# Negated maxima enter the attention scores by a selector product instead of by transfers

**Trace summary.** The page is one execution under the profiler, slowest core; times in us unless marked ns, Lnnn a source line. Parts: engine busy times, 40 slices in busy tenths (PEclk is TensorE's granted clock), DMA queues, the critical chain, the costliest instruction groups (busy, mean ns, idle before and its releaser), DMA issues.

```text
span 90.5 us, 1873 instructions; the slowest of 8 cores (87.2 to 90.5 us)
## 1 busy us (share of the span) xinstructions
PE 79.4 (88%) x644; PEld 50.5 (56%) x644; DVE 67.5 (75%) x215; ACT 46.2 (51%) x110; POOL 26.0 (29%) x64
## 2 busy tenths in 40 slices
PE   5969999999998797999999929999999999899750
PEld 3728788996776585655563312443446454376530
DVE  4745499999998896859999928708989745568850
ACT  5033779554513508660675645517978799004210
POOL 7236285804027135440545020002020260006000
PEclk9999999999999999999999995559999999999995
DMA  1866899900000000000008500000000000000011
GB/s 44 134 170 95 215 251 288 369 27 0 0 0 0 11 0 0 0 0 0 4 8 195 134 24 0 4 0 0 4 7 0 2 2 7 0 0 0 0 58 58
DMA packets 3409, 4.78 MB, mean 53 GB/s; under 512 B 264, under 2 KB 2888, under 8 KB 3144
## 3 DMA queue, kind: packets, MB, share of 16 engines
q1 hardware_dynamic: 3400, 4.66, 19.7%
HBM read 3.58 MB, written 0.26 MB: 42 GB/s over the span
## 4 chain that ended last, share of the span: by engine, by line
PE 26%; DVE 23%; ACT 9%; DMA 5%; issue 4%; POOL 4%; SPq 3%; DVEq 0%; POOLq 0%
PE p_o L962 7%; DVE neg_max L1217 6%; DMA stack<-parts 5%; PE p_max L901 5%; ACT prob L591 4%; PE p_score L939 3%; SPq L363 2%; PE p_turn L916 2%; PE gen L875 2%; PE p_o L875 2%; DVE f_gh L1177 2%; ACT parts L495 1%; DVE gated L1085 1%; PE p_max L658 1%; DVE ln_stats L998 1%
## 5 line engine op out<-in xcount | busy, mean ns | idle before, releaser
L1217 DVE TENSOR_REDUCE neg_max<-p_max 128x2 f32<-128x512 f32 x32 | 20.6, 685 | 5.9 <-PE p_max L901 5.6
L591 ACT ACTIVATE prob<-p_score 128x512 f32<-128x512 f32 x22 | 12.3, 590 | 4.6 <-PE p_score L939 3.7
L901 PE MATMUL p_max<-stack 64*128 64x256 bf16 x64 | 12.1, 303 | 1.9 <-DMA stack<-parts 1.6
L425 POOL TENSOR_TENSOR ln_rstd<-ln_v,minus_half 128x2 f32<-128x2 f32 x8 | 5.7, 711 | 16.1 <-DVE ln_v L1008 10.9
L962 PE MATMUL p_o<-prob,v_ones 128*32 128x256 f32 x128 | 9.4, 416 | 0.1
L901 PEld LDWEIGHTS p_max<-stack 64*128 64x128 bf16 x64 | 3.8, 100 | 7.9 <-DVE neg_max L1217 3.5
L939 PE MATMUL p_score<-stack 64*128 64x256 bf16 x44 | 8.2, 301 | 0.0
L460 POOL CAST neg_hi<-neg_max 128x8 bf16<-128x8 f32 (+1 forms) x6 | 1.2, 192 | 23.8 <-DVE neg_max L1217 23.8
L591 ACT ACTIVATE prob<-gen 128x512 f32<-128x512 f32 x10 | 5.9, 590 | 2.5 <-PE p_score L939 1.9
L529 ACT ACTIVATE gated<-gated 128x256 f32<-128x256 f32 x14 | 5.8, 421 | 1.1 <-DVE gated L1058 0.2
L962 PEld LDWEIGHTS p_o<-prob,v_ones 128*32 128x32 f32 x128 | 3.5, 115 | 4.0 <-issue 1.7
(11 more groups left out here) (231 smaller groups left out, 180.1 us busy)
## 6 DMA issues: line engine op xcount, KB each, us to landing
select<-in_select SPq DMA_DIRECT2D x1, 1536.0 KB, 12.2
late<-in_late SPq DMA_DIRECT2D x1, 1062.5 KB, 8.5
stack<-parts SPq DMA_DIRECT2D x6, 128.0 KB, 2.6
early<-in_early SPq DMA_DIRECT2D x1, 257.5 KB, 4.1
x_in<-in_x SPq DMA_DIRECT2D x2, 128.0 KB, 3.6
values<-in_values SPq DMA_DIRECT2D x1, 256.0 KB, 4.7
out<-x SPq DMA_DIRECT2D x2, 128.0 KB, 1.9
masks<-in_masks SPq DMA_DIRECT2D x1, 128.0 KB, 3.2
```

What stands on the lines that cost most here:

```text
L425: pool.tensor_tensor(m["rstd"][:, :], m["v"][:, :], minus_half[:, :], ALU.pow).then_inc(s["rstd_done"].sem, 1)
L591: act.activation(prob[:, n % BATCH, :, :], p_score[head % 3][:, 0, :].rearrange("p (a t) -> p a t", a=2), ACT.Exp, scale=float(HD) ** -0.5 ...
L901: mm = pe.matmul(p_max[use % 2][:, 0, a * T:(a + 1) * T], q_stack[c][rows, p, a * P:(a + 1) * P], k_stack[c][rows, p, :], start=True, stop ...
L1217: dve.tensor_reduce(neg_max[:, at.c, :, half, n // 2], p_max[use % 2][:, 0, :].rearrange("p (a s) -> p a s", a=TILES), X, ALU.max, negate= ...
```

**Starting point.**

| | before |
|---|---|
| time, median of 3 runs | 92.14 us (91.91 to 92.22) |
| the profiled execution | 92.27 us |
| its span on the slowest core (7) | 90.5 us |
| spans of the eight cores | 87.2 to 90.5 us |
| busy: TensorE, VectorE, ScalarE, GpSimd | 79.4, 67.5, 46.2, 26.0 us |
| mean granted clock on core 7 | 0.951 |

**Reference program.**

```python
q = (x @ Wq.T + bq).reshape(B, T, H, D)
k = (x @ Wk.T + bk).reshape(B, T, H, D)
v = (x @ Wv.T + bv).reshape(B, T, H, D)
q = apply_rope(q)
k = apply_rope(k)
scores = jnp.einsum('bthd,bshd->bhts', q, k) / np.sqrt(D)
attn = jax.nn.softmax(scores, axis=-1)
out = jnp.einsum('bhts,bshd->bthd', attn, v).reshape(B, T, C)
return out @ Wo.T + bo
```

**Change tried.** The spare slots are no longer used. GpSimd writes the split maxima into one of two cleared 128-column tiles, so that the turned rows of a pair's even head lie in the lower and those of its odd head in the upper row half. A third matmul of 512 columns, with a constant selector of ones (`own`) as weights, adds them to each head's scores in PSUM. Groups are 4,4,4,4 and 6,4,4,2. The steps of all engines are put in another order, and there are fewer warming products (matmuls of zeros).

```diff
-GROUPS = [[(0, 4), (4, 4), (8, 8)], [(0, 8), (8, 4), (12, 4)]]
+GROUPS = [[(0, 4), (4, 4), (8, 4), (12, 4)], [(0, 6), (6, 4), (10, 4), (14, 2)]]
...
-    "sync": """x_load.0 x_load.1 shift0.0 place0.1 place1.1 place3.1 place4.1 place2.1 place5.1 shift1.0 shift2.0 shift0.1 shift1.1
-shift2.1 store.0 store.1""",
+    "sync": """x_load.0 x_load.1 place0.1 place1.1 place3.1 place4.1 place2.1 place5.1 store.0 store.1""",
...
 # tensor
-bv.1 max7.0 max8.0 stack3.0 max9.0 max10.0 score0.0 max11.0 shift1.0 max12.0 max13.0 score1.0 max14.0 score2.0 max15.0
-score3.0 max0.1 score4.0 score5.0 max1.1 max2.1 shift2.0 max3.1 max4.1 score6.0 score7.0 max5.1 av0.0 score8.0
+shift0.0 bv.1 max8.0 max9.0 stack3.0 max10.0 max11.0 score0.0 score1.0 shift1.0 score2.0 score3.0 max12.0 max13.0
+score4.0 shift2.0 max14.0 score5.0 score6.0 max15.0 av0.0 max0.1 score7.0 score8.0 max1.1 score9.0 max2.1 shift3.0
...
 # vector
-rest_k.0 x2.1 lo_k.0 ln3_stats.1 bv_out.0 ln3_norm.1 max0.0 max1.0 max2.0 rope_q.1 max3.0 rope_k.1 max4.0 rot_k.1
-max5.0 max6.0 rest_k.1 max7.0 bv_out.1 lo_k.1 max8.0 max9.0 max10.0 max11.0 max12.0 max13.0 max14.0 max15.0 max0.1
+rot_k.0 x2.1 rest_k.0 lo_k.0 ln3_stats.1 ln3_norm.1 bv_out.0 max0.0 max1.0 max2.0 rope_q.1 max3.0 rope_k.1 max4.0
+max5.0 rot_k.1 max6.0 max7.0 rest_k.1 max8.0 max9.0 bv_out.1 lo_k.1 max10.0 max11.0 max12.0 max13.0 max14.0 max15.0
...
 WARM = {
-    "start": (19, 0), "lev4": (0, 1), "ln2_T": (1, 2), "f1_routed": (5, 1), "lev16": (0, 1), "lev128": (0, 1),
-    "ln3_T": (13, 0), "bv": (1, 0), "score0": (2, 0), "score1": (2, 0), "score3": (1, 0), "wo": (0, 5), "ln4_T": (0,
-    11), "f2_routed": (0, 3), "f2_ghT": (0, 3), "f2_out": (0, 1),
+    "start": (14, 0), "ln1_T": (4, 0), "ln3_T": (1, 0), "bq": (1, 0), "ln4_T": (0, 8), "f2_routed": (0, 1),
 }
...
+            def select_own(at):
+
+                act.wait_ge(own_rows_done.sem, 1)
+                act.activation(own[:, :, :], own_rows[:, :].unsqueeze(2).broadcast_to([P, GROUP_PAIRS, P]), ACT.Copy).then_inc(own_done.sem, 1)
...
-                        mm = pe.transpose(p_turn[0:2 * size, 0, a * P:(a + 1) * P],
-                                          shift_cols[at.c][b][:, a].rearrange("p h i n -> p (h i n)"), ident)
+                        mm = pe.transpose(p_turn[:, 0, a * P:(a + 1) * P], shift_cols[done % 2][:, a, :], ident)
...
-                    for b, (start, _) in enumerate(GROUPS[c]):
-                        if n == start:
-                            pe.wait_ge(shift_stacked[c][b].sem, 16)
+                    b, start = [(b, start) for b, (start, _) in enumerate(GROUPS[c]) if start <= n][-1]
...
                     for s in range(TILES):
-                        mm = pe.matmul(p_score[head % 3][:, 0, s * T:(s + 1) * T], k_stack[c][rows, p, s * P:(s + 1) * P],
-                                       q_stack[c][rows, p, :], start=True, stop=True)
-                    mm.then_inc(score_mm.sem, 1)
+                        pe.matmul(p_score[head % 3][:, 0, s * T:(s + 1) * T], k_stack[c][rows, p, s * P:(s + 1) * P],
+                                  q_stack[c][rows, p, :], start=s == 0, stop=False)
+                    if head == 0:
+                        pe.wait_ge(own_done.sem, 1)
+                    if n == start:
+                        pe.wait_ge(shift_done.sem, at(shift_done, b + 1))
+                    pe.matmul(p_score[head % 3][:, 0, :], own[rows, p - start // 2, :],
+                              shift_rows[c][b][rows, :].unsqueeze(1).broadcast_to([HALF, TILES, T]), start=False, stop=True).then_inc(score_mm.sem, 1)
```

More of the change, by code:

```diff
@@ L21 @@
 ACT = mybir.ActivationFunctionType
-X = mybir.AxisListType.X
+X, XY = mybir.AxisListType.X, mybir.AxisListType.XY
 P = 128
@@ L33 @@
 V_STEP = 32
-GROUPS = [[(0, 4), (4, 4), (8, 8)], [(0, 8), (8, 4), (12, 4)]]
+GROUPS = [[(0, 4), (4, 4), (8, 4), (12, 4)], [(0, 6), (6, 4), (10, 4), (14, 2)]]
 SHIFTS = len(GROUPS[0])
+GROUP_PAIRS = max(size for groups in GROUPS for _, size in groups) // 2
 BATCHES, QUADS = HEADS // BATCH, HEADS // QUAD
@@ L54 @@
 PLACED = 16 * len(PLACES)
-TWO_ONES = float(np.array([0x3F803F80], np.uint32).view(np.float32)[0])
-SHIFT_SLOT, SHIFT_STEP = 6, 32
 ROUTED = EXPERTS + EXPERTS * RANK
@@ L79 @@
-stack0.0 stack1.0 ln3_T.1 max0.0 max1.0 bq.1 max2.0 bks.1 bqs.1 max3.0 max4.0 bk.1 stack2.0 max5.0 shift0.0 max6.0
-bv.1 max7.0 max8.0 stack3.0 max9.0 max10.0 score0.0 max11.0 shift1.0 max12.0 max13.0 score1.0 max14.0 score2.0 max15.0
-score3.0 max0.1 score4.0 score5.0 max1.1 max2.1 shift2.0 max3.1 max4.1 score6.0 score7.0 max5.1 av0.0 score8.0
-score9.0 max6.1 max7.1 score10.0 av1.0 max8.1 score11.0 score12.0 max9.1 shift0.1 max10.1 score13.0 score14.0 max11.1
-score15.0 max12.1 av2.0 score0.1 score1.1 score2.1 max13.1 av3.0 shift1.1 score3.1 max14.1 score4.1 score5.1 max15.1
@@ L84 @@
[L84 to L89, removed]
@@ L90 @@
-f1_gh.0 ln2_stats.1 x2.0 ln3_stats.0 f1_max.1 ln3_norm.0 f1_rank.1 f1_weigh.1 f1_gh.1 rope_q.0 rope_k.0 rot_k.0
-rest_k.0 x2.1 lo_k.0 ln3_stats.1 bv_out.0 ln3_norm.1 max0.0 max1.0 max2.0 rope_q.1 max3.0 rope_k.1 max4.0 rot_k.1
-max5.0 max6.0 rest_k.1 max7.0 bv_out.1 lo_k.1 max8.0 max9.0 max10.0 max11.0 max12.0 max13.0 max14.0 max15.0 max0.1
-max1.1 max2.1 max3.1 max4.1 max5.1 max6.1 max7.1 max8.1 max9.1 max10.1 norm0.0 max11.1 max12.1 max13.1 norm1.0 oT.0
-max14.1 max15.1 ln4_stats.0 norm0.1 f2_max.0 f2_rank.0 norm1.1 oT.1 ln4_stats.1 f2_weigh.0 f2_gh.0 f2_max.1 f2_rank.1
@@ L95 @@
-f2_weigh.1 f2_gh.1 x4.0 x4.1""",
+    "sync": """x_load.0 x_load.1 place0.1 place1.1 place3.1 place4.1 place2.1 place5.1 store.0 store.1""",
+    "gpsimd": """ln1_rstd.0 ln1_rstd.1 row_order.1 xo.0 tot1.0 tot2.0 tot4.0 tot8.0 tot16.0 tot32.0 tot1.1 tot2.1 tot4.1 tot8.1 tot16.1
+tot32.1 xo.1 ln2_rstd.0 x1b.0 ln2_rstd.1 ln3_rstd.0 x1b.1 x2o.0 rot_q.0 rest_q.0 lo_q.0 ln3_rstd.1 rot_q.1 shift0.0
+x2o.1 rest_q.1 lo_q.1 shift1.0 shift2.0 shift3.0 shift0.1 shift1.1 shift2.1 shift3.1 ln4_rstd.0 x3b.0 ln4_rstd.1 x3b.1""",
+    "scalar": """ln1_norm.0 ln1_xT.0 ln1_norm.1 tg.0 tk.0 q_out.0 ln1_xT.1 vo_out.0 scale1.0 scale2.0 tk.1 scale4.0 scale8.0 scale16.0
@@ new lines @@
+tg.1 scale32.0 q_out.1 scale64.0 scale1.1 scale2.1 att.0 scale4.1 scale8.1 ln2_xT.0 scale16.1 scale32.1 scale64.1
+f1_exp.0 att.1 x1.0 f1_ghT_out.0 ln2_xT.1 ln3_norm.0 f1_exp.1 ln3_xT.0 x1.1 f1_ghT_out.1 hi_q.0 hi_k.0 mid_q.0 own.0
+mid_k.0 stack0.0 ln3_norm.1 wo_rows.1 ln3_xT.1 stack1.0 stack2.0 hi_q.1 hi_k.1 shift0.0 mid_q.1 mid_k.1 stack3.0
+score0.0 score1.0 shift1.0 score2.0 score3.0 score4.0 score5.0 shift2.0 score6.0 score7.0 score8.0 score9.0 shift3.0
+score10.0 score11.0 score12.0 score13.0 shift0.1 score14.0 score15.0 score0.1 score1.1 score2.1 score3.1 score4.1
@@ new lines @@
+score5.1 shift1.1 score6.1 score7.1 x3.0 shift2.1 score8.1 score9.1 score10.1 ln4_xT.0 shift3.1 score11.1 score12.1
+score13.1 score14.1 score15.1 f2_exp.0 x3.1 ln4_xT.1 f2_exp.1 f2_ghT_out.0 f2_ghT_out.1""",
+    "tensor": """ln1_T.0 zg.0 zk.0 q.0 ln1_T.1 vo.0 lev0.0 zk.1 lev1.0 lev2.0 zg.1 q.1 v.0 lev4.0 lev8.0 lev16.0 lev32.0 lev64.0 lev0.1
+lev1.1 lev128.0 y.0 lev2.1 lev4.1 ln2_T.0 v.1 f1_routed.0 lev8.1 lev16.1 lev32.1 f1_base.0 lev64.1 lev128.1 y.1
+f1_ghT.0 f1_out.0 ln2_T.1 f1_routed.1 f1_base.1 ln3_T.0 bq.0 bqs.0 f1_ghT.1 bk.0 bks.0 bv.0 f1_out.1 stack0.0
@@ new lines @@
+wo_rows.1 stack1.0 ln3_T.1 max0.0 max1.0 bqs.1 max2.0 bq.1 max3.0 bk.1 bks.1 max4.0 max5.0 stack2.0 max6.0 max7.0
+shift0.0 bv.1 max8.0 max9.0 stack3.0 max10.0 max11.0 score0.0 score1.0 shift1.0 score2.0 score3.0 max12.0 max13.0
+score4.0 shift2.0 max14.0 score5.0 score6.0 max15.0 av0.0 max0.1 score7.0 score8.0 max1.1 score9.0 max2.1 shift3.0
+max3.1 score10.0 score11.0 max4.1 score12.0 max5.1 av1.0 max6.1 score13.0 score14.0 max7.1 shift0.1 max8.1 score15.0
+score0.1 max9.1 av2.0 max10.1 score1.1 score2.1 max11.1 av3.0 score3.1 score4.1 score5.1 max12.1 max13.1 shift1.1 wo.0
@@ new lines @@
+score6.1 score7.1 max14.1 av0.1 shift2.1 max15.1 score8.1 score9.1 score10.1 av1.1 shift3.1 ln4_T.0 score11.1
+score12.1 score13.1 f2_routed.0 score14.1 score15.1 av2.1 av3.1 wo.1 ln4_T.1 f2_routed.1 f2_base.1 f2_ghT.0 f2_base.0
+f2_out.0 f2_ghT.1 f2_out.1""",
+    "vector": """ln1_stats.0 ln1_norm.0 ln1_stats.1 ln1_norm.1 g.0 k.0 qm.0 scale1.0 diag.0 scale2.0 keep1.0 scale4.0 k.1 scale8.0
+keep2.0 scale16.0 v_out.0 scale32.0 g.1 scale64.0 keep4.0 qm.1 keep8.0 scale1.1 att.0 scale2.1 diag.1 scale4.1 keep1.1
@@ new lines @@
+ln2_stats.0 scale8.1 keep2.1 scale16.1 v_out.1 scale32.1 f1_max.0 keep4.1 f1_rank.0 keep8.1 scale64.1 att.1 f1_weigh.0
+f1_gh.0 ln2_stats.1 own_rows.0 x2.0 ln3_stats.0 f1_max.1 ln3_norm.0 f1_rank.1 f1_weigh.1 f1_gh.1 rope_q.0 rope_k.0
+rot_k.0 x2.1 rest_k.0 lo_k.0 ln3_stats.1 ln3_norm.1 bv_out.0 max0.0 max1.0 max2.0 rope_q.1 max3.0 rope_k.1 max4.0
+max5.0 rot_k.1 max6.0 max7.0 rest_k.1 max8.0 max9.0 bv_out.1 lo_k.1 max10.0 max11.0 max12.0 max13.0 max14.0 max15.0
```

(45 more changed lines are left out.)

**Forecast.** It took the chain through VectorE's idle time behind the second stream's wait and half clock as the bound: -1.9 clock, -0.4 earlier scores, +0.7 selectors, +0.6 later transfers, about -1.0, so 91.1 us, range 88.4 to 93.4.

**Effect.** Run time went down by 3.2%.

| | before | after |
|---|---|---|
| time, median | 92.03 us (91.87 to 92.22, 4 runs) | 89.11 us (88.49 to 89.76, 4 runs) |
| ratio to before | | 0.968 (95% interval 0.959 to 0.977) |
| the profiled execution | 92.27 us | 88.49 us |
| its span on the slowest core | 90.5 us (core 7) | 86.7 us (core 1) |
| spans of the cores, median | 88.6 us | 86.3 us |

In some executions the cores of one die run longer at a lower granted clock, whatever the kernel, and the times and ratios here leave those executions out. The last row but one holds most of the gain of 2.9 us: 2.6 us of it lie between the first maximum and the last exponential. What comes after the last exponential takes 14.6 us on core 7 before and 14.5 us on core 1 after.

What follows compares the result with a forecast made beforehand.

Steps and rivals of the forecast that it cites:

- The clock may hold: TensorE's wait for the second stream's placing transfers: filled with work, it may keep the clock from 0.50; -2.1 us, weighted -1.9.
- VectorE's idle time of 2.13 us: Idle time ahead of a maximum, behind a slow weighted sum, on the chain; most of it counted as saved if the clock holds.
- the heads moved ahead of the second stream's maxima: Heads 4 to 6 and the first weighted sum, issued earlier on TensorE to give it work in the wait for placing transfers.
- The selectors, +0.7 us unhidden: 32 added TensorE products, 25 behind the landing: 2.8 us in all, 1.0 us given back by the moved weighted sum, perhaps 0.7 unhidden.
- The pairing: Selector products on the two row halves start 0.01 us apart, so each costs a head about 0.11 us, twice that unpaired.
- -0.4 us for earlier scores: Term of the forecast sum for scores that come earlier on TensorE: -0.4 us.
- Taking the transfers away saves nearly nothing by itself: The six shift transfers are hidden near the end behind ScalarE's earlier exponentials, so removing them alone saves nearly nothing.
- +0.6 us for the later placing transfers: The second stream's k remainder is queued one maximum later, which puts its transfers back about 0.6 us.

**Why the prediction came out on the right side, and where its sum was wrong.**

**The main cause.** A new order of the steps with smaller groups of heads, which only the selector makes possible. With the selector, scores can follow the maxima without a transfer between, so the first stream's scores and its first weighted sum are done while the second stream's stacks are still on their way, and fewer are left for the end. It takes both. The selector alone in the old order and groups took 1.009 times the time of before, the new order and groups with the transfers kept 1.102 times, both together 0.968 times. From the selector alone to both, at a clock of 1.00 in either, the stretch from the start of the first maximum to the start of the last exponential shrank from 35.5 to 33.0 us.

The parts of that stretch, divided at the second stream's first maximum and at the last maximum (us, medians of the cores, in the last two rows of the six cores whose clock held):

| kernel | to the second stream's first maximum | on to the last maximum | on to the last exponential | sum |
|---|---|---|---|---|
| before | 14.0 | 15.5 | 6.1 | 35.6 |
| before, with 16 products of zeros in the wait | 14.9 | 13.2 | 6.1 | 34.1 |
| selector alone, old order and groups | 14.0 | 14.0 | 7.5 | 35.5 |
| after | 13.9 | 14.2 | 4.9 | 33.0 |
| after, with the scores of heads 4 to 6 and the first weighted sum put back behind the landing | 13.3 | 16.1 | 4.9 | 34.3 |
| after, with the old groups | 15.4 | 15.2 | 5.2 | 35.8 |

From the selector alone to both, VectorE gets through its maxima no earlier. What shrinks is what is left when it has: on core 0, 14 us behind the first maximum 4 exponentials have begun with the selector alone and 7 in the kernel after; behind the last maximum 11 are left and 8. The rows of the selector alone, core 0, with a last part of 73.8 - 66.4 = 7.4 us:

```profile
L1237 DVE TENSOR_REDUCE neg_max<-p_max x32: 654/682/694, 38.3 to 66.4; 128x2 f32<-128x512 f32 x32
L599 ACT ACTIVATE prob<-p_score x22: 591/597/628, 48.8 to 73.8; 128x512 f32<-128x512 f32 x22
```

The held clock is worth about as much, 2.4 us, but the selector's products cost 2.3 us, so that these two cancel.

**"The clock may hold", -1.9 us.** Right in kind, and a little too small. Before, all eight cores fell to 0.50 behind TensorE's wait for the placing transfers; after, none did there. Products of zeros in that wait, with nothing else changed, held the clock on every core. Behind the landing the kernel then took 19.3 us to the last exponential instead of 21.6 us. The products themselves ran past the landing and cost 0.9 us ahead of it, so that 1.5 us of the stretch were left and a ratio of 0.990 (0.983 to 0.997). The forecast put VectorE's idle time of 2.13 us down to the clock; with the clock held and the old order 0.83 us of it was left, and the shorter waits elsewhere made up the rest of the 2.4 us. The Trainium skill, in TensorE: Matmul & The Clock Gate, under What's actually happening, says that "the default state is throttled, and activity releases the throttle"; this run agrees as far as products of zeros were enough to keep the clock at 1.00.

**What held it.** The prediction laid it on the heads moved ahead of the second stream's maxima. The selector alone, in the old order, held the clock on all cores, so those heads were not needed for it. Moving the scores of heads 4 to 6 and the first weighted sum back behind the landing let the clock fall on only two cores of eight, but cost 1.3 us of the stretch where it did not fall.

**"The selectors, +0.7 us unhidden."** Too small: 2.3 us in the old order. Behind the landing the selector alone took 21.5 us at a clock of 1.00, the transfers in the same order at the same clock 19.3 us. What a selector costs inside the new order was not measured apart. The pairing was right where heads of both row halves meet: two products of 512 columns start 0.01 us apart and are through 0.22 us later. The Trainium skill, in TensorEngine Tiling (Array Packing), under Key Properties, says that different tiles can load weights and multiply in parallel; the trace agrees with these starts.

**"-0.4 us for earlier scores."** This is the term that was most wrong: 2.5 us (35.5 to 33.0 us). Smaller groups and the reshuffled order were taken as a small bonus of the change, where they are its use. With the old groups in the new order the stretch was 35.4 to 36.1 us on the cores whose clock held. With the scores of heads 4 to 6 and the first weighted sum put back in the new order the whole gain in time was gone (ratio 1.003), with the clock of the slowest core fallen; where the clock held it cost 1.3 us of the stretch. How the 2.5 us divide stays open: small groups in the old order were not tried, and neither were the order of the other engines and the fewer warming products apart.

**"Taking the transfers away saves nearly nothing by itself."** It fits (ratio 1.009 with the selector alone, which is its price less whatever the transfers had cost), and yet it misleads: a hidden transfer still says where its reader may stand. In the new order TensorE waited 7.0 us on one core for the transfers that were hidden in the old one.

**"+0.6 us for the later placing transfers."** The last of them is issued 10.3 us behind the first maximum instead of 9.9 us (medians of the cores), so 0.4 us later, and on seven of eight cores TensorE had work until it landed. On the eighth it landed 3.82 us after its issue, and the stretch of that core is 34.4 us instead of 33.0 us.

Sum, in the stretch: -2.4 for the clock, +2.3 for the selector, -2.5 for order and groups, together -2.6 us; the measured time fell by 2.9 us against the 1.0 us that was forecast. The side was right in part by luck: the clock that was to carry the gain is used up by the selector, and the gain comes from the term that was put at 0.4 us. The parts are not independent, either, as the selector's products themselves held the clock in the old order.

What the ratios show beyond the stretch was not traced to a cause: from the selector alone to both it is 4.1%, 3.7 us of 92 us, against 2.5 us of stretch. When the stretch begins differs by up to 2 us between cores of one execution (38.1 to 40.0 us before), and the slowest core sets the time. It began at 40.0 us on the slowest core of the selector alone and at 37.8 us on that of the kernel after; in another execution of the kernel after one core began at 40.4 us, so the late beginnings are not gone with the change.

**What to carry to other kernels.**

A transfer that is hidden is not free: it fixes the order around it. Before a hidden transfer is called worthless, ask which steps could stand earlier without it, price the kernel with that order, and try the new mechanism and the new order apart, since each alone can be a loss. When an engine that executes in order has a known wait, put work that is ready in front of it. Work that only fills the wait, like products of zeros, costs time as soon as it outlasts it. How much is ready depends on how early its whole chain began, and moving only the last steps of a late chain makes the next engine wait.

**What the runs showed of the hardware.**

- How long TensorE idles in one piece does not by itself say whether its clock falls. In the kernel before, the idle time at the placing transfers was 0.33 to 1.68 us by core, and the granted clock went to 0.50 behind it on all eight. With the selector alone it was 0.56 to 1.09 us on six cores, and the clock stayed at 1.00 on all eight. In another execution of the kernel after, one core idled there for 2.31 us in one piece and stayed at 1.00.
- The slowest of the six placing transfers of a core, all of one size, took 3.2 to 4.5 us to land before and 2.8 to 3.8 us after, and 5.4 us on one core in that other execution, whose stretch became 35.3 us instead of 33.0 us. One late transfer on one core costs nearly as much as the order and the groups gain, and the slowest core sets the time.
